# Keys scattered into place by DMA, and attention worked in pairs of heads

## The chip, the cores and the metric

The kernel runs on the 8 cores of one Trainium2 chip. Each core computes a quarter of one of the two sequences, and the cores don't talk to each other. The metric is the device time of the slowest core, in microseconds.

## The reference

Each of the 2 sequences has 1024 tokens of 256 numbers. Four layers follow each other, each conditioned on a 64-number vector:

```
L0  h = x * (scale * rsqrt(mean(x^2)));  val, gate = split(h @ up.T)
    x = x + quantise(val * gelu(gate)) @ ternary(down).T
L1  x = x + relu(x @ Wd_b.T + bd) @ Wu_b.T + bu         # Wd_b, Wu_b made from the condition
L2  a = gamma * rmsnorm(x) + beta;  q, k, v = a @ Wq.T, a @ Wk.T, a @ Wv.T   # 16 heads of 16
    x = x + alpha * (softmax(0.25 * q @ k.T) @ v) @ Wo.T ; then a gated MLP (silu) of 1024
L3  layer norm, scaled and shifted by the condition
```

Queries are needed for the core's own 256 tokens only (2 tiles of 128), keys and values for all 1024 tokens (8 tiles). Everything is float32; products are made of a high and a low half in the round format that TensorE takes (hi*hi + lo*hi + hi*lo).

## The kernel before, in words

Every engine's instruction list is written out by hand, and semaphores tie them together. Each list runs in order, so an instruction that waits holds back all behind it. Tokens come in three parts (SUBS): part 0 is tiles 0 to 3, part 1 tiles 4 and 5, part 2 tiles 6 and 7.

**Ahead of attention.** For each part, the adapter of L1 runs (adapter_down, relu, relu_low, adapter_up, x2), then squares2, the reciprocal root on POOL (sub_rstd), normed on DVE, turn_normed on PE, affine on ACT and the low halves (input_halves on DVE, AL on POOL for part 0). project(n) multiplies with the q, k and v weights. PROJ_BANKS lists nine products: eight of one token tile with the k and v weights together (6 matmuls of 512 columns), and one for the queries (Q_UNIT, 12 of 256 columns).

**Keys into stacks.** A score product needs, for two heads, the 64 rows of each: high, high and low halves of the keys, and ones. ACT (projected) writes high halves and v, DVE (projected_low) the low ones, into KT, with tokens on the partitions. PE then turns KT (turn, 4 transposes at a time, L1152), and ACT or DVE copies the bank to KS (L542, L805). TURNS lists 20 such turns, 16 for keys and 4 for queries. POOL fills the ones and zeros of KT (L411 to L433).

**Maxima.** Softmax needs the maximum of each row of scores. A unit M is one head, one tile of queries and up to 512 keys: PE makes scores (L1184) in a bank, DVE reduces them (L906, 512 elements). Of each of the 8 pairs of heads there are 8 such units; negate (L881) puts the minimum of the negated maxima into QT, and a unit T turns that pair's queries again (L1190, L641). EARLY = 2 pairs are done whole before the exponentials, AHEAD = 2 more for part 0, which makes 24 units; 40 units stand beside the exponentials, by the plan in attention_plan. The 24 are interleaved with turns on PE.

**Exponentials.** Four groups of four heads. In each of 16 steps of a group, PE makes scores transposed (L1342; four matmuls of 256 columns every second step), ACT takes the exponential of one 512 wide bank (L659), and PE weighs v with it (weigh, L1231, 16 records a call). Units O and W (L1199, L1195) and the last products follow. keep_warm (L1357, L1360) repeats products only after the exponentials. POOL splits the gated MLP's weights (ghRaw, ooRaw) beside them.

**The SP queue** issues all loads in order. After the projections (wait on proj_mm) come woRaw, ghRaw and ooRaw, L357 to L360.

## Time and profile before

| | us |
|---|---|
| three runs | 234.06, 232.29, 234.53; median 234.06 |
| span of the profiled execution, slowest core (core 3) | 231.8 |
| spans of the eight cores | 222.0 to 231.8 |
| PE busy | 202.7 (87%) |
| DVE busy | 142.6 (62%) |
| ACT busy | 107.2 (46%) |
| POOL busy | 59.2 (26%) |

The span goes from the first to the last instruction of a core. The time of the profiled execution itself isn't listed apart from the runs; what lies around the span is read as the 2.3 us between 231.8 and the median. Busy shares are means over stages with different limits, so the attention stage is read by stretches below.

### The profile page before, as it was taken

The page shows a single profiled execution, that of the slowest core. Times are in us where ns is not written, and L with a number is a line of the kernel's source. Part 1 is how long each engine was busy: PE and PEld are TensorE (multiplying, and loading weights), DVE is VectorE, ACT ScalarE, POOL GpSimd, SP SyncE. Part 2 cuts the span into 40 slices and gives each one's busy share as a digit, 9 for nine tenths or more (in the row PEclk, how much of TensorE's full clock was granted, in tenths as well). Part 3 has the DMA queues.
Part 4 walks back from the last instruction along what each step waited for, and adds up shares of the span by engine and source line. Part 5 has one row for each costly group of instructions (what it writes and reads, how often), then busy time and mean ns, then how long its engine had stood idle before and what let it go on. Part 6 is the DMA issues. An engine that isn't in the chain of part 4 may idle for free.

```text
span 231.8 us, 3871 instructions; the slowest of 8 cores (222.0 to 231.8 us)
## 1 busy us (share of the span) xinstructions
PE 202.7 (87%) x1529; PEld 146.0 (63%) x1529; DVE 142.6 (62%) x265; ACT 107.2 (46%) x217; POOL 59.2 (26%) x60
## 2 busy tenths in 40 slices
PE   4953799999999996997599989999999997989990
PEld 3931677766665762785488657666565644559990
...
DMA packets 7937, 28.42 MB, mean 123 GB/s; under 512 B 1008, under 2 KB 2480, under 8 KB 5616
## 3 DMA queue, kind: packets, MB, share of 16 engines
...
q14 instruction: 5, 0.04, 0.1%
...
## 4 chain that ended last, share of the span: by engine, by line
PE 55%; DMA 16%; DVE 15%; ACT 7%; issue 3%; SPq 2%; POOL 1%; POOLq 0%; DVEq 0%; ACTq 0%
PE PS L1019 11%; DMA ring<-in_genT 9%; DMA RAW<-in_upT 8%; PE PS L980 7%; PE PS L1184 6%; PE PS L1231 6%; PE PS L1386 5%; PE PS L1152 4%; PE PS L1038 4%; DVE NM L906 3%; ACT PT L659 3%; PE PS L1342 3%; PE PS L1060 2%; DVE wuL L694 1%; ACT QTS L566 1%
## 5 line engine op out<-in xcount | busy, mean ns | idle before, releaser
L906 DVE TENSOR_REDUCE NM<-PS 128x1 f32<-128x512 f32 (+1 forms) x64 | 41.4, 685 | 10.7 <-PE PS L1184 10.6
L659 ACT ACTIVATE PT<-PS 128x512 f32<-128x512 f32 x64 | 33.9, 618 | 4.9 <-PE PS L1342 4.7
L1019 PE MATMUL PS<-upH,HH 128*128 128x512 f32 x64 | 23.3, 447 | 7.3 <-ACT upH L551 4.6
L1184 PE MATMUL PS<-KS,QS 64*128 64x256 f32 (+1 forms) x96 | 24.5, 374 | 1.4 <-DVE NM L906 0.9
L559 ACT ACTIVATE HID<-PS,st 128x512 f32<-128x512 f32 x16 | 10.9, 688 | 30.6 <-PE PS L1019 23.9
L383 POOL TENSOR_SCALAR st<-st 128x4 f32<-128x4 f32 (+2 forms) x8 | 1.5, 192 | 87.4 <-ACT junk L475 29.1
L813 DVE SCALAR_TENSOR_TENSOR HID<-PS,st,HID 128x512 f32<-128x512 f32 x16 | 11.9, 747 | 18.0 <-PE PS L1019 18.0
L1019 PE MATMUL PS<-upH,HL 128*128 128x512 f32 x64 | 21.0, 411 | 0.0
L1019 PE MATMUL PS<-upL,HH 128*128 128x512 f32 x64 | 20.9, 409 | 0.0
L1038 PE MATMUL PS<-ring,cond 128*32 128x256 f32 x256 | 17.6, 400 | 3.0 <-DMA ring<-in_genT 3.0
L1184 PEld LDWEIGHTS PS<-KS,QS 64*128 64x128 f32 x96 | 13.6, 192 | 9.8 <-issue 5.8
L1019 PEld LDWEIGHTS PS<-upH,HH 128*128 128x128 f32 x64 | 11.7, 204 | 12.8 <-ACT upH L551 6.1
L1231 PE MATMUL PS<-PT,VS 128*32 128x256 f32 x256 | 17.1, 385 | 1.5 <-ACT OTS L647 1.1
L1342 PE MATMUL PS<-QS,KS 64*128 64x256 f32 x128 | 17.1, 311 | 0.9 <-ACT PT L659 0.9
L1019 PEld LDWEIGHTS PS<-upH,HL 128*128 128x128 f32 x64 | 13.0, 203 | 3.2
L1342 PEld LDWEIGHTS PS<-QS,KS 64*128 64x128 f32 x128 | 11.9, 185 | 4.5 <-ACT PT L659 2.5
L1019 PEld LDWEIGHTS PS<-upL,HH 128*128 128x128 f32 x64 | 12.5, 197 | 3.4 <-DVE upL L723 0.4
L1038 PEld LDWEIGHTS PS<-ring,cond 128*32 128x32 f32 x256 | 7.1, 112 | 10.3 <-DMA ring<-in_genT 4.5
L566 ACT ACTIVATE QTS<-PS 128x1024 bf16<-128x1024 bf16 x8 | 8.2, 1024 | 11.1 <-PE PS L1050 11.1
L1231 PEld LDWEIGHTS PS<-PT,VS 128*32 128x32 f32 x256 | 6.8, 109 | 7.4 <-ACT PT L659 2.8
L542 ACT ACTIVATE KS<-PS 128x512 fp32r<-128x512 f32 x15 | 8.8, 597 | 5.3 <-PE PS L1152 5.1
L723 DVE TENSOR_TENSOR upL<-RAW,upH 128x1024 fp32r<-128x1024 f32 x4 | 4.9, 1224 | 10.2 <-ACT upH L551 10.2
...
## 6 DMA issues: line engine op xcount, KB each, us to landing
...
```

The costliest lines, as they stand in the source:

```text
L559: nc.scalar.activation(HID[:, t % 2, half * W:(half + 1) * W], PS[:, (2 * u) % 3, :], ACT.Gelu, scale=rs0[:, t:t + 1]).then_inc(gelu_made, 1)
L566: nc.scalar.activation(QTS[:, v % 2, :, :].rearrange("p f n -> p (f n)"), PSB[:, 0:FF], ACT.Copy).then_inc(qt_read, 1)
L659: nc.scalar.activation(PT[:, e % PTS, :], PS[:, EXP_BANKS[e % 4], :], ACT.Exp, scale=0.25).then_inc(exp_made, 1)
L813: nc.vector.scalar_tensor_tensor(h, PS[:, (2 * u + 1) % 3, :], rs0[:, t:t + 1], h, ALU.mult, ALU.mult).then_inc(hid_made, 1)
L906: nc.vector.tensor_reduce(dst, src, AX.X, ALU.max, negate=True).then_inc(s1_read[bank], 1)
L980: mm = nc.tensor.matmul(dst, stationary[a], moving[b_], start=(first and n == 0), stop=(last and n == 2))
L1019: mm = nc.tensor.matmul(PS[:, n % 3, :], (HH, HL)[a][c][:, k, cols], (upH, upL)[b_][:, k, w:w + W], start=(a, b_, k) == (0, 0, 0), stop=(b ...
L1038: mm = nc.tensor.matmul(PS[32 * j:32 * j + 32, 4 + d // PIECES, 0:D], cond2[:, 32 * e:32 * e + 32], ring[:, d % RING, first:first + D], st ...
L1184: mm = nc.tensor.matmul(PS[:, bank, cols], QS[rows, p, P * a:P * a + P], KS[rows, p, keys], start=True, stop=True)
L1231: mm = nc.tensor.matmul(PS[32 * h:32 * h + 32, 7, 0:OWN], VS[:, kt, 4 * g + h, :], PT[:, (4 * J + h) % PTS, OWN * kk:OWN * kk + OWN], star ...
L1342: mm = nc.tensor.matmul(PS[:, EXP_BANKS[(e + j) % 4], OWN * kk:OWN * kk + OWN], KS[rows, p, P * kt:P * kt + P], QS[rows, p, :], start=True ...
L1386: mm = nc.tensor.matmul(PS[:, 5 + f % 3, OWN * vg:OWN * vg + OWN], (ghH, ghL)[a][:, k, ws], (A5H, A5L)[b_][:, k, :], start=(a, b_, k) == ( ...
```

## The change

- Keys are projected with the weight stationary, so they come out transposed: head dimensions on the partitions, tokens along the row (PROJ, kind K; values and queries have products of their own). Their halves go to KH (ACT) and KL (DVE). POOL puts the k weights' columns in another order when it splits them.
- SP copies KH (twice) and KL (once) into the rows of KS by DMA, six DMAs for each part of the tokens (scatter_keys, semaphores k_in). POOL sets all of KS to one before that (key_ones). The 16 turns of keys go, 4 turns of queries stay. SP's loads for later wait for all nine projections.
- The rows of a head are ordered by dimension, four to each, in QT and KS.
- A unit M holds both heads of a pair in two banks: one reduction of 1024 elements on DVE. AHEAD is 6: 20 of the 32 units come before the exponentials, 12 beside them. Up to there they use banks 2, 3 and banks 0, 1 in turn; beside the exponentials they all use banks 0, 1.
- A unit T turns four heads, once a group.
- An exponential covers 1024 elements in two banks, 32 in all, on banks 3, 4 and 5, 6. PT has 4 places of 1024.
- No product is added between the maxima; keep_warm stays where it was.

The diff, cut to its core:

```diff
-TURNS = (("Q", 0, 0, 2, 0, 0), ("K", 0, 0, 1, 1, 1), ("K", 0, 1, 1, 0, 0), ("K", 4, 0, 2, 5, 0),
-         ("K", 0, 2, 1, 1, 0), ("Q", 0, 2, 2, 0, 0), ("K", 0, 3, 1, 1, 0), ("K", 6, 0, 2, 4, 0),
-         ("K", 0, 4, 1, 5, 0), ("K", 0, 5, 1, 7, 0), ("Q", 0, 4, 2, 0, 0), ("K", 0, 6, 1, 6, 0),
-         ("K", 0, 7, 1, 1, 0), ("Q", 0, 6, 2, 4, 0), ("K", 4, 2, 2, 5, 0), ("K", 6, 2, 2, 7, 0),
...
+
+TURNS = ((0, 0, 0), (2, 1, 1), (4, 0, 0), (6, 1, 1))
...
+PLACES = (2, 0)
...
 TURN5_BANKS = (4, 6)
...
 
...
-    before = turned(0) + turned(1)
-    late = 3
...
+    turn = [("T", g, 0, 0) for g in range(GRP)]
+    steps = [[m[2][:1], m[2][1:], [], m[3][:1], [], m[3][1:], [], turn[1:2] + m[4][:1]],
+             [[], m[4][1:] + [("O", 0, 0, 0)], [], m[5][:1], [], m[5][1:], [], turn[2:3] + m[6][:1]],
+             [[], m[6][1:] + [("O", 1, 0, 0)], [], m[7][:1], [], m[7][1:], [], turn[3:]],
+             [[], [("W", 0, 0, 0)], [], [("O", 2, 0, 0)], [], [], [], []]]
...
+def unit_place(n):
+
+    if n < BESIDE:
+        return n % 2
+    return int(KINDS[n] == "M")
...
-            sp.wait_ge(proj_mm, 7)
+            def scatter_keys(u):
+
+                first, n = SUBS[u]
+                tokens = slice(P * first, P * (first + n))
+                made = (2, 4, 5)[u]
+                sp.wait_ge(ks_ones, RING)
+                for part, (src, sem_) in enumerate(((KH, high_made), (KL, low_made))):
+                    sp.wait_ge(sem_, made)
+                    for r in ((0, 1), (2,))[part]:
+                        for j in range(2):
+                            sp.dma_start(KS[SLOT * j + r:SLOT * j + SLOT:4, :, tokens].bitcast(F32),
+                                         src[:, j, tokens].bitcast(F32)).then_inc(k_in[u], 16)
+
+            for u in range(NS):
+                scatter_keys(u)
+
+            sp.wait_ge(proj_mm, len(PROJ))
...
-            nc.gpsimd.memset(QT[:, :, :, RANK:SLOT].bitcast(F32), 0.0).then_inc(qt_zeros, 1)
...
-            gp.wait_ge(xt_split, NC)
-            gp.wait_ge(value_mm, 8)
-            nc.gpsimd.memset(KT[:, 0:4, :, RANK:RANK + 1].bitcast(F32), 1.0)
-            nc.gpsimd.memset(KT[:, 0:4, :, RANK + 1:SLOT].bitcast(F32), 0.0).then_inc(kt_ones, 1)
...
+            def key_ones(s):
+                gp.wait_ge(gen_mm, 2 * PIECES - RING + s + 1)
+                nc.gpsimd.memset(KS[:, 2 * s:2 * s + 2, :].bitcast(F32), 1.0).then_inc(ks_ones, 1)
+
+            for s in range(RING - 1):
+                key_ones(s)
             gp.wait_ge(ld_qkv, 16)
-            halves(qkvH[:, :, :], qkvL[:, :, :], qkvRaw[:, :, :]).then_inc(qkvw_ready, 1)
+            for k in range(KD):
+                hi, lo = (w[:, k, 0:D].rearrange("c (j d p) -> c j d p", j=2, d=DH) for w in (qkvH, qkvL))
+                halves(hi, lo, qkvRaw[:, k, 0:D].rearrange("c (p j d) -> c j d p", j=2, d=DH))
+            halves(qkvH[:, :, D:], qkvL[:, :, D:], qkvRaw[:, :, D:]).then_inc(qkvw_ready, 1)
+            key_ones(RING - 1)
...
-            gp.wait_ge(qt_read, NT)
-            gp.wait_ge(y_mm, NT)
-            gp.wait_ge(value_mm, 2 * NT)
-            nc.gpsimd.memset(KT[:, 4:8, :, RANK:RANK + 1].bitcast(F32), 1.0)
-            nc.gpsimd.memset(KT[:, 4:8, :, RANK + 1:SLOT].bitcast(F32), 0.0).then_inc(kt_ones, 1)
...
-            gp.wait_ge(turn_mm, len(TURNS))
...
-                k = PS[:, bank, 0:D].rearrange("p (h d) -> p h d", d=DH).unsqueeze(2).broadcast_to([P, HEADS, 2, DH])
-                t = n - (n > Q_UNIT)
-                if t == 0:
-                    act.wait_ge(kt_ones, 1)
+                if kind == "K":
+                    dst, src = key_part(KH, n)
+                    nc.scalar.activation(dst, src, ACT.Copy).then_inc(high_made, 1)
+                elif kind == "V":
                     act.wait_ge(vs_ones, 1)
-                if t == 4:
-                    act.wait_ge(kt_ones, 2)
-                nc.scalar.activation(KT[:, t , :, 0:2 * DH].rearrange("p h (r d) -> p h r d", r=2), k,
-                                     ACT.Copy).then_inc(high_made, 1)
-                nc.scalar.activation(VS[:, t, :, 0:DH], PS[:, bank, D:2 * D].rearrange("p (h d) -> p h d", d=DH),
-                                     ACT.Copy).then_inc(v_made, 1)
-
-            def query_high():
-                act.wait_ge(proj_mm, Q_UNIT + 1)
...
             projected(0)
+            projected(1)
             x1_high(3)
-            query_high()
+            projected(2)
+            projected(3)
             affine(1)
             relu(2)
-            projected(2)
-            projected(3)
-            squares2(2)
             projected(4)
             projected(5)
+            squares2(2)
             turned(0)
-            affine(2)
             projected(6)
             turned(2)
+            affine(2)
             projected(7)
-            turned(3)
-            turned(4)
             projected(8)
-            for n in range(5, 8):
-                turned(n)
             act.wait_ge(tar_made, 1)
             nc.scalar.activation(l3add[:, :], l3add[:, :], ACT.Tanh).then_inc(tanh_made, 1)
...
+                        nc.scalar.activation(QS[:, 2 * p:2 * p + 2, :],
...
-                    e = 16 * g + s
-                    act.wait_ge(s2_mm, e + 1)
-                    if e % 4 == 0 and e >= PTS:
-                        act.wait_ge(pv_mm, e // 4 - 1)
-                    nc.scalar.activation(PT[:, e % PTS, :], PS[:, EXP_BANKS[e % 4], :], ACT.Exp, scale=0.25).then_inc(exp_made, 1)
-                    if s == 4 and g >= 1:
+                for s in range(8):
+                    e = 8 * g + s
+                    act.wait_ge(s2_mm, 2 * e + 2)
+                    if e % 2 == 0 and e >= PTS:
...
             projected_low(0)
+            projected_low(1)
             x1_low(3)
-            projected_low(Q_UNIT)
+            projected_low(3)
             relu_low(2)
             input_halves(1)
-            projected_low(2)
             x2(2)
-            projected_low(3)
-            projected_low(4)
+            projected_low(5)
             normed(2)
-            projected_low(5)
             turned(1)
+            turned(3)
             unit = [0]
 
...
                     n = unit[0]
...
                         else:
-                            dst, src = maximum[:, q:q + 1], PS[:, bank, :]
-                        nc.vector.tensor_reduce(dst, src, AX.X, ALU.max, negate=True).then_inc(s1_read[bank], 1)
-                        if (c, j) == (NS - 1, 1):
-                            dve.wait_ge(s1_read[bank], bank_uses(n))
+                            dst, src = NM2[:, p, c, 2 * q:2 * q + 2], PS[:, bank:bank + 2, :]
+                        nc.vector.tensor_reduce(dst, src, AX.X, ALU.max, negate=True).then_inc(s1_read[place], 1)
+                        if c == NS - 1:
+                            dve.wait_ge(s1_read[place], place_uses(n))
                             negate(p)
                     elif kind == "O":
-                        normalise(p, bank)
...
-            units(first_units[:2])
-            projected_low(6)
-            units(first_units[2:4])
+            units(first_units[1:2])
             projected_low(7)
-            units(first_units[4:5])
-            projected_low(8)
...
+            units(first_units[2:] + ahead_units + second_units + last_units + before)
             for g in range(GRP):
...
+                if kind == "K":
+                    for c in ((m,) if u == 0 else range(KD)):
+                        dst = PS[:, bank, 0:width[u]] if u == 0 else PS[:, bank, width[u] * c:width[u] * (c + 1)]
+                        cs = slice(P * c, P * c + P)
+                        for k in range(KD):
+                            mm = passes(dst, (qkvH[:, k, cs], qkvL[:, k, cs]), (AH[u][:, k, :], AL[u][:, k, :]),
+                                        k == 0, k == KD - 1)
+                else:
+                    cols = slice(2 * D, 3 * D) if kind == "Q" else slice(D, 2 * D)
+                    for i in range(2):
+                        a = P * (m + i - SUBS[u][0])
+                        ts = slice(a, a + P)
+                        for k in range(KD):
+                            mm = passes(PS[:, bank, D * i:D * i + D], (AH[u][:, k, ts], AL[u][:, k, ts]),
...
-                        rows, keys = slice(SLOT * j, SLOT * j + SLOT), slice(P * first, P * (first + tiles))
+                        keys = slice(P * first, P * (first + tiles))
                         for a in ((q,) if q >= 0 else range(OT)):
                             cols = slice(0, W) if q >= 0 else slice(P * tiles * a, P * tiles * (a + 1))
-                            mm = nc.tensor.matmul(PS[:, bank, cols], QS[rows, p, P * a:P * a + P],
-                                                  KS[rows, p, keys], start=True, stop=True)
-                    elif kind == "T":
-                        pe.wait_ge(neg_made, p + 1)
...
-                            src = QT[:, i, 2 * p:2 * p + 2, :].rearrange("p h e -> p (h e)").bitcast(F32)
-                            mm = nc.tensor.transpose(PS[:, bank, P * i:P * i + P], src, identF[:, :])
+                            for j in range(2):
+                                rows = slice(SLOT * j, SLOT * j + SLOT)
+                                mm = nc.tensor.matmul(PS[:, bank + j, cols], QS[rows, p, P * a:P * a + P],
+                                                      KS[rows, p, keys], start=True, stop=True)
+                                if cols.stop == W:
+                                    mm.then_inc(s1_mm, 1)
+                        continue
...
             turn_x1(3)
-            project(Q_UNIT)
+            project(2)
+            project(3)
             turn_normed(1)
             adapter_down(2)
-            project(2)
-            project(3)
+            project(4)
             adapter_up(2)
-            project(4)
             project(5)
             turn(0)
             turn(1)
-            turn_normed(2)
             project(6)
             turn(2)
-            turned_stacks(1)
+            turn(3)
+            turn_normed(2)
+            turned_stacks(len(TURNS) - 1)
+            pe.wait_ge(k_in[0], 96)
...
             project(7)
...
             project(8)
...
+            units(first_units[2:])
+            for n, u in enumerate(ahead_units + second_units + last_units):
+                if n == len(ahead_units):
+                    pe.wait_ge(k_in[1], 96)
+                if n == len(ahead_units + second_units):
+                    pe.wait_ge(k_in[2], 96)
+                units([u])
             units(before)
...
+            pe.wait_ge(low_made, 5)
+            pe.wait_ge(v_made, 4)
...
+                for s in range(8):
+                    e = 8 * g + s
+                    I, p = s // 2, 2 * g + s % 2
+                    if s == 0:
+                        t = turned_at["T", g]
+                        pe.wait_ge(s1_read[unit_place(t)], place_uses(t))
+                    if e >= 2:
+                        pe.wait_ge(exp_made, e - 1)
```

## Rows read from the trace of the kernel before

**Rows 1.** The trace in stretches of the attention stage: busy us, TensorE clock, DMA share, GB/s.

```profile
131.80:155.00 23.20, 22.35 (x117) 14.86 (x116) 16.38 (x29) 14.27 (x28) 3.17 (x3) 0.93 0.51 148
155.00:168.60 13.60, 13.06 (x134) 8.32 (x136) 12.08 (x23) 11.40 (x23) 13.14 (x8) 1.00 0.00 1
168.60:179.70 11.10, 10.68 (x124) 6.72 (x120) 9.22 (x18) 8.53 (x19) 10.81 (x7) 1.00 0.01 2
179.70:190.80 11.10, 10.68 (x127) 6.40 (x129) 6.45 (x14) 9.41 (x21) 3.17 (x4) 1.00 0.01 1
190.80:198.90 8.10, 6.46 (x90) 3.40 (x82) 0.92 (x3) 7.26 (x17) 0.00 (x0) 1.00 0.01 2
```

**Rows 2.** Groups by form, 92 to 205 us: busy us, mean ns, idle before.

```profile
L906 DVE TENSOR_REDUCE NM<-PS 128x1 f32<-128x512 f32 x32 | 21.1, 686 | 6.1 <-PE PS L1184 6.1
...
L820 DVE TENSOR_REDUCE st<-HID 128x1 f32<-128x1024 f32 x2 | 2.4, 1215 | 0.0
...
L659 ACT ACTIVATE PT<-PS 128x512 f32<-128x512 f32 x64 | 33.9, 618 | 4.9 <-PE PS L1342 4.7
...
L542 ACT ACTIVATE KS<-PS 128x512 fp32r<-128x512 f32 x15 | 8.8, 597 | 5.3 <-PE PS L1152 5.1
...
L566 ACT ACTIVATE QTS<-PS 128x1024 bf16<-128x1024 bf16 x2 | 2.0, 1025 | 3.7 <-PE PS L1050 3.7
...
L422 POOL MEMSET VS<- 128x2048 f32 x1 | 2.3, 2343 | 0.0
```

**Rows 3.** PE in order of time: start us, us, engine, line, operation.

```profile
118.82 0.28 PE L980 MATMUL PS<-qkvL,AH 128*128 128x256 f32 x1
...
118.94 0.28 PE L980 MATMUL PS<-qkvH,AL 128*128 128x256 f32 x1
...
131.80 0.50 PE L1184 MATMUL PS<-KS,QS 64*128 64x512 f32 x2
...
150.36 0.66 PE L1152 MATMUL PS<-identF,KT 128*128 128x128 f32 x4
...
150.94 0.49 PE L1184 MATMUL PS<-KS,QS 64*128 64x512 f32 x1
```

**Rows 4.** ACT in order of time.

```profile
120.33 1.09 ACT L533 ACTIVATE QT<-PS 128x512 fp32r<-128x512 f32 x2 [0.51 <-PE PS L980]
...
125.88 0.42 ACT L502 ACTIVATE junk<-X 128x256 f32<-128x256 f32 x1 [0.63 <-DVE X L771]
```

**Rows 5.** DVE in order of time.

```profile
127.92 1.42 DVE L779 TENSOR_SCALAR XN<-X,st 128x256 f32<-128x256 f32 x2
...
145.99 0.17 DVE L881 TENSOR_REDUCE QT<-NM 128x4 fp32r<-128x12 f32 x1
...
155.53 3.25 DVE L906 TENSOR_REDUCE NM<-PS 128x1 f32<-128x512 f32 x5 [0.32 <-PE PS L1184]
```

**Rows 6.** POOL in order of time.

```profile
101.39 0.19 POOL L383 TENSOR_SCALAR st<-st 128x4 f32<-128x4 f32 x1 [4.55 <-ACT junk L502]
```

**Rows 7.** DMA, landing time on the page; issue on the SP queue.

```profile
woRaw<-in_woT SPq DMA_DIRECT2D x1, 256.0 KB, 3.4
...
131.84 3.06 SPq L359 DMA_DIRECT2D ghRaw<-in_ghT  x4
```

**Rows 8.** PE in order of time, in the exponential stretch.

```profile
186.50 0.81 PE L1342 MATMUL PS<-QS,KS 64*128 64x256 f32 x8
187.24 0.44 PE L1190 MATMUL PS<-identF,QT 128*128 128x128 f32 x2
187.61 1.07 PE L1231 MATMUL PS<-PT,VS 128*32 128x256 f32 x16
188.61 0.50 PE L1342 MATMUL PS<-QS,KS 64*128 64x256 f32 x4
```

**Rows 9.** The trace in stretches around an idle gap of PE.

```profile
110.00:112.00 2.00, 0.00 (x0) 0.00 (x0) 1.97 (x2) 0.84 (x2) 1.55 (x2) 1.00 0.00 0
...
114.00:116.00 2.00, 2.00 (x11) 1.66 (x11) 0.69 (x1) 0.46 (x1) 0.00 (x0) 0.50 0.00 0
```

310 lines of the change are left out of this document (133 added, 177 removed), and 1 row of the table TURNS.

## The prediction

> **What bounds the kernel now.** I read the attention stage by stretches first [rows 1], then the engines' order of time in it. From the first maxima unit at 131.8 us to the first product for an exponential at 155.0 lie 23.2 us. PE is busy for 22.35 of them with 16 turns of keys, projections and scores, DVE for 16.4. The exponentials take 43.9 us, to 198.9: stretches of 13.6, 11.1, 11.1 and 8.1 for the four groups. In the second and third PE is busy 10.7 of 11.1 while ACT has 8.5 and 9.4: PE bounds them. In the fourth ACT is busy 7.3 of 8.1 and there are no maxima. The reader should see two stages, bound by PE in different ways; what comes before 116 and after 199 the change hardly touches.
>
> **Prices.** Half a thousand elements of maxima cost DVE 0.686 us, and a reduction of 1024 out of SBUF 1.215 [rows 2]. The trace has none of 1024 out of two banks. Five of 512 back to back take 3.25, so 0.65 each [rows 5]; overlap is some 0.04. I take 1.215 less that, 1.17, as it is the same operation on the same number of elements. The ends: 1.06 (the slope (1.215 - 0.686) / 512 alone, with no start) and 1.30 (twice 0.65). An ACT copy grows from 0.60 at 512 to 1.025 at 1024 elements [rows 2], 0.43 more. Exponentials of 512 take 0.618 and follow each other at about 0.50 (16 in the fourth stretch's 8.1, rows 1). So one of 1024 has a pace of 0.93, between 0.86 (twice 0.43) and 1.0 (twice 0.50).
>
> **Stage 1, to the first maximum: +3.2 us.** PE's columns are the same: six products of 512 or twelve of 256, at 0.12 each [rows 3], come to 1.4 us a product either way. But their order changes. Before, one product stood ahead of the queries', and ACT copied q at 120.3 [rows 4]. Now two of keys and one of values stand ahead, 2.8 us more, less 0.1 of waiting: 123.0. Behind these copies, in order, wait affine(1), relu(2), and on DVE the low halves of both, so adapter_up(2) and x2(2) are 2.2 to 2.7 later. squares2(2), at 125.9 before [rows 4], now stands behind projected(5) as well, whose product needs the halves of part 1 (127.4), runs 1.4 and is copied in 0.6: so it starts at 129.6. normed(2) moves from 127.9 [rows 5] to 131.6 and lasts 1.4. Then follow turned(1) on DVE (0.65), turn(3) on PE (0.5), turned(3) (0.65) and their signals. Units start at 135.0 instead of 131.8 [rows 3].
>
> SP's scatter must be in by then. KH is whole at 120.5 and KL at 121.2. Four loads were issued in 3.06 us, and 256 KB landed in 3.4 [rows 7]. The trace shows no copy within SBUF. Six of 256 KB take 3.06 x 6/4 + 3.4 = 8.0 if they overlap, and 6 x 3.4 = 20.4 if they don't. I take 8, since the loads of these rows do overlap; it lands by 129 and costs nothing. Without that cover it is a rival below. The Trainium skill's page "DMA: Bandwidth & Descriptors", in the section on the anatomy of one DMA, prices one at about 2.0 us and its bytes over 436 GB/s, which would be 5.6 us for these 1.57 MB: hidden too. Parts 1 and 2 are half as large and needed over 15 us after. The 12 DMAs and three waits behind them delay woRaw, ghRaw and ooRaw by some 10 us; they are first used on PE after 199, and POOL loses its wait for the last turn (155), so this costs nothing.
>
> POOL gets four memsets of the 2.34 us kind [rows 2] instead of small ones. Three fit ahead of the qkv load, while it waits for DMA. The fourth and some 1 us more for splitting in pieces fill 3.3 of the 4.55 us that POOL stood idle at 101.4 [rows 6]: nothing, and if that cover were gone, its excess would fall on normed(0).
>
> **Stage 2, first maximum to first exponential: 23.2 becomes 29.6, +6.4.** First unit, 0.6 until DVE starts, 1.2 on DVE, 1.3 for input_halves(2), 2.9 for two products of part 2 (24 x 0.12), 0.6 for the next unit: 6.6. The other 18 units follow at DVE's pace: 18 x 1.17 = 21.1. PE needs only about 0.43 for each, hidden under DVE in two places. Two small reductions (0.17, rows 5) with signals are 0.4. Turn of four heads (four transposes 0.58, rows 3), copy 0.60 and signals: 1.5. The 16 key turns that go (0.58 each, 9.3 us of PE) and 15 or so ACT copies of 0.60 were time of PE and ACT; with DVE now the bound, they buy nothing here. With 20 units at 1.06 or 1.30 it is 2.2 less or 2.6 more.
>
> **Stage 3, exponentials: 43.9 becomes 37.0, -6.9.** On PE four score matmuls cost 0.37 (eight from 186.50 to 187.24), weighing 1.00, two transposes 0.37 [rows 8], a unit of four 256 wide matmuls 0.37 like the scores. Group 0: 8 x 0.37 + 3 x 1.0 + 5 units 1.9 + turn 0.6 + 0.6 (two units in successive steps share one place, so the second waits for DVE) = 9.1. Group 1: 3.0 + 4.0 + 1.5 + 0.6 + 0.4 = 9.5. Group 2: 9.1. Group 3 goes by ACT: 8 x 0.93 + 0.4 + 0.4 of handing over = 8.2. Sum 35.9, and 1.1 where groups meet (a turn's copy sits behind an exponential, some 0.25 each) and for the handover of only two places. The same prices give 10.9 for group 1 of before, against 11.1. The gain is 16 fewer maxima of 512 on PE's list here (40 become 24: 3.0 us), and the first group, whose 13.6 us held DVE's busy 12.1 of maxima and the last turns.
>
> **Clock: +1.6.** After an idle gap (PE busy 0.00 from 110 to 112) the granted clock stood at 0.50, 1.2 GHz, from 114 to 116 [rows 9]. After the change PE is nearly idle twice around 132 to 138, and then the products of part 2 follow. In full at 1.2 GHz they cost 2.9 more; the row's 2 us at half cost 1.0. I take 1.6, nearer the row. During the maxima a slow PE (0.86 a unit) stays hidden under 1.17.
>
> **Sum.** 3.2 + 6.4 - 6.9 + 1.6 = +4.3 on a span of 231.8: 236.1, and with 2.3 around it 238.4, against a median of 234.06 (+1.9%).
>
> **Rivals.**
> *Clock stays low, 242.* PE streams for 0.43 of every 1.17 us over 21 us, so its clock may be low when the exponentials begin, where PE is the bound. For it: between 110 and 116 the drop followed little work. Against: in stretch 131.8 to 155.0, also with gaps, the mean was 0.93 [rows 1]. At half speed for 3 to 4 us of group 0 and through both products it adds 3.6. The Trainium skill, "TensorE: Matmul & The Clock Gate", section "HAM oscillation", says that recurring pauses between bursts make each burst start at the low clock; by that rule it is this case. Chance 0.10.
> *Scatter serial, 244.* At 20.4 us it lands at 140.9 and the first unit is 5.9 later. For it: nothing in the trace copies SBUF to SBUF, 16 partitions at a time. Against: 8.0 leaves 6 us of slack. Chance 0.07.
> *ACT sets the pace of the exponentials, 232.6 (not slower).* If PE always has scores ready, the stage is 32 x 0.93 + 3 x 0.6 + 3 x 0.4 = 32.8: 11.1 less in place of 6.9, and if the clock costs nothing, 231.8 + 9.6 - 11.1 = 230.3, +2.3. It decides once PE's work for two steps, 1.74 + a unit of 0.37, falls below 1.86. For it: group 3 of before ran at ACT's pace. Against: groups 1 and 2 were PE's. Chance 0.13.
>
> **Numbers.** The forecast has 0.70; its own range is 235 to 242 (reductions -2.2 to +2.6, clock 0 to 2.9, not all at once). What a measurement can tell from no change is about 1%: 231.7 to 236.4. Of the forecast 0.12 falls below 236.4; of the ACT case 0.07 falls below 231.7, with reductions at their lower end. So faster 0.07, same 0.06 + 0.12 = 0.18, slower 0.58 + 0.17 = 0.75. A range of 233.5 to 245 leaves out most of the ACT case and the worst of the scatter.
>
> **What would show it.** First unit near 135, first exponential near 164.7 with reductions of about 1.2 us back to back and PE waiting for them; 37 us from there to the last weighing; granted clock near 0.5 in the products of part 2. A first exponential before 160, or an exponential stage under 34 us, would make it wrong.

## The result, and the profile after

The changed kernel takes 244.95 us, the median of four runs (241.91 to 245.50), where the kernel before has 234.30 on the same chip. The ratio is 1.046, with a 95% interval of 1.039 to 1.054. The forecast was +1.9%; the direction was right, and the size was less than half of it. The time lies outside the 235 to 242 us that the prediction called its own range, and 0.05 us inside the wide one of 233.5 to 245. The profiled execution has a span of 240.1 us on core 3.

The table is read from PE's order of time on each of the 8 cores, and gives medians over them. Stage 1 goes from the first product of the projections to the first unit of maxima, stage 2 to the first score product of the exponentials, stage 3 to the start of the last weighing. What lies before and after is the same in all kernels within the noise of the loads (the part behind the last weighing is 32.9 to 33.0 everywhere), so the three stages hold the difference, which is 11.6 us in their medians for 10.65 in the time. Ratios are taken against the kernel before on the same chip; as the chips differ, times of two rows are not compared.

| kernel | stage 1 | stage 2 | stage 3 | sum | time, us | ratio (95%) |
|---|---|---|---|---|---|---|
| before | 15.70 | 22.30 | 43.84 | 81.8 | 234.3 | 1 |
| forecast (stage 2 with the clock's 1.6) | 18.9 | 30.3 | 36.9 | 86.1 | 238.4 | 1.019 |
| after | 19.91 | 31.39 | 42.12 | 93.4 | 244.95 | 1.046 (1.039 to 1.054) |
| e1_fill | 20.24 | 29.20 | 42.10 | 91.5 | 244.78 | 1.038 (1.027 to 1.049) |
| e2_o_later | 19.58 | 31.45 | 41.34 | 92.4 | 245.59 | 1.042 (1.031 to 1.052) |
| e3_order | 15.84 | 31.16 | 42.44 | 89.4 | 240.63 | 1.023 (1.016 to 1.031) |
| e4_ahead4 | 19.57 | 26.62 | 46.89 | 93.1 | 245.56 | 1.048 (1.040 to 1.055) |
| e5_fill_through | 20.09 | 29.78 | 40.19 | 90.1 | 242.91 | 1.036 (1.025 to 1.046) |
| e6_steps | 19.59 | 31.42 | 39.77 | 90.8 | 242.61 | 1.036 (1.027 to 1.044) |
| e7_all | 15.83 | 29.52 | 37.86 | 83.2 | 234.68 | 1.004 (0.997 to 1.011) |
| e8_scatter_alone | 19.58 | 23.65 | 46.88 | 90.1 | 242.18 | 1.035 (1.031 to 1.040) |
| e9_scatter_warm | 16.59 | 32.03 | 45.53 | 94.2 | 245.98 | 1.051 (1.045 to 1.056) |
| e10_all_between | 15.84 | 28.84 | 37.86 | 82.5 | 234.15 | 0.999 (0.995 to 1.002) |
| e11_fill_turns | 19.59 | 29.72 | 40.19 | 89.5 | 242.75 | 1.038 (1.032 to 1.045) |
| e12_scatter_turns | 15.83 | 23.24 | 43.56 | 82.6 | 234.63 | 0.999 by the medians, no interval |
| e13_turn_single | 16.70 | 28.33 | 46.51 | 91.5 | 241.59 | 1.035 (1.023 to 1.048) |
| e14_half_products | 15.82 | 30.04 | 46.34 | 92.2 | 244.14 | 1.049 (1.037 to 1.062) |

The forecast's row puts its changes on the medians before. Some executions of each kernel are slower by some per cent; the ratios leave them out, and the profiled ones of e2, e7 and e13 are of that kind. The stage 3 that e7 shows is the same within 0.02 us on all its cores, and is met again in e10; e2's and e13's stages are used as rough values.

The trace of after in stretches, on core 3; columns as in rows 1 (length, busy us of PE, weight load, DVE, ACT and POOL, then TensorE's clock, DMA share, GB/s). The exponentials begin at 164.7:

```profile
133.30:141.00 7.70, 5.48 (x31) 4.54 (x30) 4.31 (x7) 1.62 (x3) 0.00 (x0) 0.72 0.07 18
141.00:164.70 23.70, 14.25 (x50) 6.53 (x50) 20.79 (x20) 2.99 (x5) 16.35 (x11) 0.57 0.57 172
164.70:174.30 9.60, 8.71 (x80) 5.89 (x80) 4.29 (x5) 6.03 (x7) 9.31 (x7) 0.60 0.00 0
174.30:184.00 9.70, 8.52 (x110) 4.78 (x106) 5.20 (x8) 7.96 (x10) 4.41 (x4) 1.00 0.01 2
```

Against [rows 1] the maxima have changed hands: DVE is busy 20.8 of 23.7, where PE was busy 22.35 of 23.2. PE's clock is at half from 145.1 to 172.4 us, the last 7.7 us of it within the exponentials, where PE is the bound. Before, it stood at 1.00 there.

PE of after, in order of time (start, length, line and operation, count, idle time before and its releaser):

```profile
133.29 1.22 PE L1206 MATMUL PS<-KS,QS 64*128 64x512 f32 x4
...
136.96 0.27 PE L996 MATMUL PS<-AL,qkvH 128*128 128x256 f32 x1
...
138.66 0.41 PE L996 MATMUL PS<-qkvH,AL 128*128 128x256 f32 x1
...
143.06 0.50 PE L1206 MATMUL PS<-KS,QS 64*128 64x512 f32 x2 [1.07 <-DVE NM L927]
...
162.79 1.09 PE L1217 MATMUL PS<-identF,QT 128*128 128x128 f32 x4 [1.96 <-DVE QT L902]
164.66 0.80 PE L1351 MATMUL PS<-QS,KS 64*128 64x256 f32 x4 [0.78 <-ACT QS L667]
...
168.78 1.93 PE L1258 MATMUL PS<-PT,VS 128*32 128x256 f32 x16
...
179.68 0.41 PE L1226 MATMUL PS<-identF,OTS 128*128 128x128 f32 x2 [0.76 <-ACT OTS L673]
```

The products of part 2 start at full clock (about 0.12 us apart, as in rows 3) and end at half (0.21 apart). A weighing at 168.8 takes 1.93 us where [rows 8] have 1.07. At 179.7 PE waits for a copy that ACT does behind an exponential.

DVE of after: the maxima, and the low half of the queries.

```profile
121.72 1.08 DVE L817 TENSOR_TENSOR QT<-PS,QT 128x512 fp32r<-128x512 f32 x1 [3.49 <-ACT QT L565]
...
141.78 19.32 DVE L927 TENSOR_REDUCE NM<-PS 128x2 f32<-128x1024 f32 x17 [1.99 <-PE PS L1206]
```

ACT of after: the queries' copies, and exponentials.

```profile
119.63 2.06 ACT L565 ACTIVATE QT<-PS 128x512 fp32r<-128x512 f32 x2 [0.84 <-PE PS L996]
...
180.59 3.84 ACT L683 ACTIVATE PT<-PS 128x1024 f32<-128x1024 f32 x4 [1.05 <-PE PS L1351]
...
201.13 5.97 ACT L683 ACTIVATE PT<-PS 128x1024 f32<-128x1024 f32 x6
```

The page of after: two groups, and the scatter's DMAs (kilobytes, us from issue to landing; the last line is from its list of DMAs).

```profile
L927 DVE TENSOR_REDUCE NM<-PS 128x2 f32<-128x1024 f32 (+1 forms) x32 | 37.7, 1220 | 20.2 <-PE PS L1206 20.2
L683 ACT ACTIVATE PT<-PS 128x1024 f32<-128x1024 f32 x32 | 31.0, 1026 | 8.6 <-PE PS L1351 8.5
...
KS<-KH SPq DMA_DIRECT2D x4, 256.0 KB, 3.8
KS<-KH SPq DMA_DIRECT2D x8, 128.0 KB, 2.3
...
KS<-KL SPq DMA_DIRECT2D x2, 256.0 KB, 5.2
```

The queries' two copies take 2.06 us where [rows 4] have 1.09 for the same elements: q is now written to every fourth place of a head's rows, and no longer to 16 places in a row. A pair's reduction takes 1.22 alone and 19.32 / 17 = 1.14 in a row. Exponentials follow each other at (5.97 - 1.03) / 5 = 0.99.

### The profile page after: what moved, and what is told of

It is laid out like the page before. It is cut to its first block, busy times and chain, and to the rows that moved or that the text cites. A ratio compares the mean times of both kernels' runs of the same rounds, so it can differ in the third digit from the quotient of the medians.

```text
span 240.1 us, 3721 instructions; the slowest of 8 cores (235.4 to 240.1 us)
## 1 busy us (share of the span) xinstructions
PE 197.4 (82%) x1501; PEld 142.6 (59%) x1501; DVE 140.0 (58%) x230; ACT 94.0 (39%) x156; POOL 66.6 (28%) x64
## 4 chain that ended last, share of the span: by engine, by line
PE 49%; DVE 20%; DMA 12%; ACT 10%; SPq 4%; issue 3%; POOL 1%; POOLq 0%; DVEq 0%; ACTq 0%
DMA ring<-in_genT 12%; PE PS L1035 12%; DVE NM L927 11%; PE PS L996 10%; PE PS L1392 5%; ACT PT L683 5%; PE PS L1054 4%; PE PS L1258 3%; PE PS L1351 3%; PE PS L1076 3%; PE PS L1206 2%; SPq L354 2%; DVE XN L804 2%; PE PS L1066 1%; ACT QTS L596 1%
## 5 line engine op out<-in xcount | busy, mean ns | idle before, releaser
L927 DVE TENSOR_REDUCE NM<-PS 128x2 f32<-128x1024 f32 (+1 forms) x32 | 37.7, 1220 | 20.2 <-PE PS L1206 20.2
L683 ACT ACTIVATE PT<-PS 128x1024 f32<-128x1024 f32 x32 | 31.0, 1026 | 8.6 <-PE PS L1351 8.5
L1206 PE MATMUL PS<-KS,QS 64*128 64x256 f32 (+1 forms) x96 | 21.2, 505 | 7.6 <-DVE NM L927 7.6
L1206 PEld LDWEIGHTS PS<-KS,QS 64*128 64x128 f32 x96 | 10.6, 252 | 19.6 <-DVE NM L927 13.4
L1035 PE MATMUL PS<-upH,HL 128*128 128x512 f32 x64 | 20.8, 408 | 0.0
L1258 PE MATMUL PS<-PT,VS 128*32 128x256 f32 x256 | 18.1, 402 | 0.5 <-ACT PT L683 0.5
L1054 PE MATMUL PS<-ring,cond 128*32 128x256 f32 x256 | 16.5, 384 | 2.4 <-DMA ring<-in_genT 2.4
L1035 PEld LDWEIGHTS PS<-upH,HH 128*128 128x128 f32 x64 | 11.7, 202 | 11.1 <-issue 9.5
L1351 PE MATMUL PS<-QS,KS 64*128 64x256 f32 x128 | 14.1, 328 | 2.4 <-ACT QS L667 2.0
L1351 PEld LDWEIGHTS PS<-QS,KS 64*128 64x128 f32 x128 | 10.4, 211 | 5.7 <-ACT PT L683 1.9
L596 ACT ACTIVATE QTS<-PS 128x1024 bf16<-128x1024 bf16 x8 | 8.2, 1024 | 11.6 <-PE PS L1066 11.6
L845 DVE TENSOR_SCALAR HID<-HID,st 128x1024 f32<-128x1024 f32 x8 | 10.6, 1321 | 0.3
L667 ACT ACTIVATE QS<-PS 128x512 fp32r<-128x512 f32 x4 | 2.4, 598 | 20.7 <-PE PS L1217 20.5
```

The source lines that it names most:

```text
L596: nc.scalar.activation(QTS[:, v % 2, :, :].rearrange("p f n -> p (f n)"), PSB[:, 0:FF], ACT.Copy).then_inc(qt_read, 1)
L683: nc.scalar.activation(PT[:, e % PTS, :], PS[:, bank:bank + 2, :].rearrange("p b n -> p (b n)"), ACT.Exp, scale=0.25).then_inc(exp_made, 1)
L927: nc.vector.tensor_reduce(dst, src, AX.X, ALU.max, negate=True).then_inc(s1_read[place], 1)
L1035: mm = nc.tensor.matmul(PS[:, n % 3, :], (HH, HL)[a][c][:, k, cols], (upH, upL)[b_][:, k, w:w + W], start=(a, b_, k) == (0, 0, 0), stop=(b ...
L1054: mm = nc.tensor.matmul(PS[32 * j:32 * j + 32, 4 + d // PIECES, 0:D], cond2[:, 32 * e:32 * e + 32], ring[:, d % RING, first:first + D], st ...
L1206: mm = nc.tensor.matmul(PS[:, bank + j, cols], QS[rows, p, P * a:P * a + P], KS[rows, p, keys], start=True, stop=True)
```

## The experiments

The theory after this reading had four parts: the order of the projections costs stage 1; DVE's pace sets stage 2, plus a clock term; the low clock costs the first group of exponentials; and waits from where units are placed cost the second and third. The rivals were the scatter as the cause of stage 1, units beside exponentials as cheap, and the clock as harmless or as the whole of the loss.

**e1_fill.** Products that nobody reads, as long as the maxima last.

```diff
+            def fill(count):
+                for _ in range(count):
+                    nc.tensor.matmul(PS[:, 7, :], QS[:, 0, 0:P], QS[:, 0:2, :].rearrange("p a n -> p (a n)"),
+                                     start=True, stop=True)
...
+            fill(4)
             project(7)
...
                 units([u])
+                fill(2)
```

> The changed kernel with products of 512 columns into an idle bank added on PE: four ahead of the projections of part 2, two behind each maxima unit that comes before the exponentials (18 of them). Theory A (the low clock costs time): the clock stays at 2.4 GHz from the first unit on; the two projections take 2.9 us in place of about 4.0, the first group of exponentials about 10.5 us in place of 12.1, so the stretch from first unit to first score product is 30 us (31.4 before on most cores), from there to the last weighing 39.5 to 40.5 (42.1 to 42.5): ratio about 1.033 against 1.046. Rival (DVE sets the pace in the first group too, and PE is only late by coincidence): the clock rises and the stretches stay within 0.5 us, ratio 1.044 or more, or a little above if the fillers delay the units.

Stage 2 fell by 2.2 us to 29.20, somewhat more than expected, and stage 3, where about 2 us less were expected, didn't move. Core 2 of e1 in stretches:

```profile
140.00:150.00 10.00, 10.00 (x37) 4.24 (x36) 10.00 (x10) 0.00 (x0) 5.38 (x5) 1.00 0.91 253
150.00:160.00 10.00, 7.97 (x38) 3.94 (x38) 8.72 (x10) 0.40 (x1) 9.76 (x7) 1.00 0.34 118
160.00:170.00 10.00, 8.61 (x84) 5.79 (x88) 4.71 (x5) 6.61 (x8) 9.79 (x6) 0.66 0.01 2
```

PE of the same core where the maxima end:

```profile
158.93 0.63 PE L1222 MATMUL PS<-identF,QT 128*128 128x128 f32 x4 [1.53 <-DVE QT L902]
160.34 0.79 PE L1359 MATMUL PS<-QS,KS 64*128 64x256 f32 x4 [0.78 <-ACT QS L667]
```

The clock was full through the maxima and fell all the same: PE stood idle for 1.53 and 0.78 us about the queries' turn, its next products ran at half clock, and it stayed there to 167.1 us, about as far into the first group as in after. So e1 by itself doesn't price the low clock in stage 3.

**e5_fill_through** is e1 with six fillers before that turn and five behind it (and with another part of QS as their input):

```diff
+            fill(6)
             units(before)
+            fill(5)
```

> Fillers as in the first filler run, with six more ahead of the turn of the first four heads and five behind it, so that PE has work until the first score product. That run had the clock at 1.00 through the maxima and at 0.50 again from about 164 to 171 us, behind PE's idle 2 us at the turn, and its exponential stage stayed at 42.1. Theory A2 (the stage's first group pays for that second drop): the clock stays up, the first group takes 9.5 to 10 us in place of 11.5 to 12.1 and the stage 39.5 to 40.5; first unit to first score product stays at 29.2; ratio 1.025 to 1.03. Rival (the first group is bound by the exponentials and by DVE's reductions in one place, not by PE's clock): the clock rises and the stage still takes 41.5 or more.

Core 2 of e5 in stretches:

```profile
150.00:160.00 10.00, 9.94 (x43) 4.52 (x41) 10.00 (x10) 0.00 (x0) 8.91 (x7) 1.00 0.95 294
160.00:170.00 10.00, 8.55 (x73) 5.80 (x74) 6.13 (x9) 4.64 (x6) 9.78 (x7) 1.00 0.03 13
```

The clock is full throughout there, and on every core from 140 us on. Stage 3 is 40.19, 1.9 less than after, within what was expected. That is the price of the low clock among the exponentials.

**e11_fill_turns** is e5 with two turns (128x128, float32) for each filler product:

```diff
-                    nc.tensor.matmul(PS[:, 7, :], QS[:, 6, 0:P], QS[:, 6:8, :].rearrange("p a n -> p (a n)"),
-                                     start=True, stop=True)
+                    for i in range(2):
+                        nc.tensor.transpose(PS[:, 7, P * i:P * i + P], QS[:, 6, P * i:P * i + P].bitcast(F32), identF[:, :])
```

> As the run with fillers through to the exponentials, but each filler is two transposes of 128 by 128 float32 and not a product of 512 columns. The kernel before had transposes between its maxima and its clock stood at 0.93 there. If transposes hold the clock as products do: granted clock 0.95 or more through the maxima, exponentials 40.2 as there. If they don't: about 0.5 to 0.6 through the maxima as in the changed kernel, exponentials 42 or more.

Stages 2 and 3 are those of e5 (29.72 and 40.19), and on core 2 the clock is 1.00 from 134 us on. In this stream turns hold the clock as well as products do.

**e2_o_later** and **e6_steps** move units among the steps of the exponentials. e2 moves unit O by one step; e6 puts the maxima into even steps as well:

```diff
-    steps = [[m[2][:1], m[2][1:], [], m[3][:1], [], m[3][1:], [], turn[1:2] + m[4][:1]],
-             [[], m[4][1:] + [("O", 0, 0, 0)], [], m[5][:1], [], m[5][1:], [], turn[2:3] + m[6][:1]],
-             [[], m[6][1:] + [("O", 1, 0, 0)], [], m[7][:1], [], m[7][1:], [], turn[3:]],
+    steps = [[m[2][:1], [], m[2][1:], [], m[3][:1], m[3][1:], [], turn[1:2] + m[4][:1]],
+             [m[4][1:], [], [("O", 0, 0, 0)] + m[5][:1], [], m[5][1:], [], turn[2:3] + m[6][:1], []],
+             [m[6][1:], [], [("O", 1, 0, 0)] + m[7][:1], [], m[7][1:], [], turn[3:], []],
```

> The changed kernel with the unit O of groups 1 and 2 one step later (step 2 in place of step 1), nothing else. Theory B: PE waits 0.76 us for ACT's copy of the weighed values in each of these groups, ACT then stands idle 1.05 us; without that, groups 1 and 2 take 9.7 to 10.0 us each in place of 10.73, so the exponential stage is 1.5 to 2.0 us shorter, ratio 1.038 to 1.040. Rival (each group is bound by PE's work or by the handing over of two places): the wait moves elsewhere, the groups stay within 0.3 us of 10.7, ratio 1.045.

> The changed kernel with the units beside the exponentials at other steps: maxima at even steps, two steps apart, O at step 2 of groups 1 and 2, the turns for groups 2 and 3 at step 6 in place of 7 (so that ACT copies them before the last exponential of the group). Units, matmuls and banks are the same. Theory B2 (a third of the missing gain of the stage lies in where the units stand): the exponential stage falls from 42.1 to 39.5 to 40.5, with groups 1 and 2 at 9.5 to 9.8 in place of 10.7. Rival (the handing over between exponentials and score products over two places sets the groups): not under 41.3, which moving O alone gave.

Stage 3 is 0.8 shorter in e2, where 1.5 to 2.0 were expected, and 2.35 in e6, as expected, with the clock still low. That is the price of the waits. Where a unit's bank or its input comes from DVE or ACT, and the unit stands directly ahead of the scores of a step, PE's list stops and ACT is left without scores. PE of e10, which has e6's steps, in its second group:

```profile
172.44 0.50 PE L1361 MATMUL PS<-QS,KS 64*128 64x256 f32 x4
173.11 0.41 PE L1231 MATMUL PS<-identF,OTS 128*128 128x128 f32 x2 [0.16 <-ACT OTS L673]
173.45 0.50 PE L1211 MATMUL PS<-KS,QS 64*128 64x256 f32 x4
```

Unit O waits 0.16 us there, where it waited 0.76 in after.

**e3_order** puts the queries third among the projections, and lets the adapter of part 2 go ahead of the later ones, much as in the kernel before (on ACT affine(1), relu(2) and squares2(2), on DVE relu_low(2), x2(2) and normed(2), on PE adapter_down(2) and adapter_up(2) move up with it).

```diff
-PROJ = (("K", 0, 0, 0), ("K", 0, 1, 1), ("V", 0, 0, 5), ("Q", 0, 0, 7), ("V", 0, 2, 5),
+PROJ = (("K", 0, 0, 0), ("K", 0, 1, 1), ("Q", 0, 0, 7), ("V", 0, 0, 5), ("V", 0, 2, 5),
```

> The changed kernel with another order ahead of the maxima: queries are projected third, ahead of the first values; turn_normed(1), affine(1), relu(2) and input_halves(1) come ahead of ACT's two copies of q; squares2(2) ahead of the copies that follow. Theory C (the chain through part 2 was pushed back by the order, not by the amount of work or the scatter): the stretch from the first k product to the first maxima unit falls from 19.6 to 21.0 us to 15 to 16.5, ratio about 1.028. Rival D (the scatter of the keys, or PE's work, sets it): not under 19 us, and PE is seen to wait for the scatter; ratio 1.044 or more.

Stage 1 is 15.84, against 19.91 of after and 15.70 of before; the others stay. The whole of stage 1's loss was the order: the copies of q are as slow as in after, but affine(1) and relu(2) no longer stand behind them. The scatter is the same in e3 and lies beside the work.

**e4_ahead4** has AHEAD = 4, so that four more units go beside the exponentials, in a plan of steps laid out anew for them.

```diff
-AHEAD = 6
+AHEAD = 4
...
```

> The changed kernel with AHEAD = 4 in place of 6: 16 units of maxima before the exponentials and 16 beside them, in place of 20 and 12. Theory E (the maxima before the exponentials go at DVE's pace of 1.13 us a unit with PE and ACT waiting): the stretch to the first score product falls by 4 x 1.13 = 4.5 us to about 27; the exponentials gain four units at 0.37 to 0.43 each on PE, plus some waits for the single place, 2 to 3 us; net 1.5 to 2.5 us faster, ratio about 1.037. Rival (the single place of two banks makes the units beside the exponentials cost as much as DVE's time): the exponential stage grows by 4.5 us or more and the ratio is 1.046 or above.

Stage 2 is 4.8 shorter and stage 3 4.8 longer. DVE of e4, in the exponentials:

```profile
163.40 1.23 DVE L927 TENSOR_REDUCE NM<-PS 128x4 f32<-128x1024 f32 x1 [3.28 <-PE PS L1206]
165.53 1.23 DVE L927 TENSOR_REDUCE NM<-PS 128x4 f32<-128x1024 f32 x1 [0.92 <-PE PS L1206]
```

DVE is idle 0.92 us between two reductions that PE could have fed one behind the other in two places: beside the exponentials all maxima use banks 0 and 1, and PE may write the next pair only after DVE has read the last. By 4.8 / 4 a unit costs 1.2 there, as much as ahead of them, so moving them gains nothing either way. (The new steps may have a part in the 4.8; no run separates it.)

**e7_all** is e3, e5 and e6 together; **e10_all_between** is e7 with the maxima of part 0 between the two last products:

```diff
             project(7)
-            project(8)
             units(first_units[2:])
+            project(8)
```

> The changed kernel with the other projection order, the units at other steps and the fillers through to the exponentials, together. If the three are separate costs they add up: first k product to first unit 15.8, first unit to first score product 28 to 29.2, exponentials 37 to 38.5, sum 82 against 81.8 of the kernel before: ratio 0.995 to 1.01. Rival (they overlap, or stages hand their waits on): the sum is 84 or more and the ratio above 1.015.

> All three repairs in pairs, and the last two products of part 2 no longer back to back: two maxima units and more stand between them, so DVE has reductions while PE projects. In the run of the three repairs DVE stood idle 3.3 us there. Theory: first unit to first score product 27 to 28 in place of 29.5, the other stretches as in that run (15.8 and 37.9), sum 81, ratio 0.99 to 1.00 (1.004 there). Rival (the units in between need the places and PE's time in the same order): within 0.5 us of 29.5.

Stage 3 is 37.86 in both. From 42.12 that is 4.26 less, and 1.93 of e5 and 2.35 of e6 make 4.28: the two costs add. With stage 1 back, e10 comes to 0.999 of the kernel before. The sum of e7, 83.2, lies between the 82 expected of three separate costs and the 84 of the rival. Putting units between the two products took 0.7 us off stage 2, where 1.5 to 2.5 were expected. It is the best version with pairs, and it is no faster than the kernel before.

**e8_scatter_alone** has the projections and the scatter of after, with the units of single heads, the 64 exponentials and the plan of before:

```diff
-PTS = 4
+PTS = 8
...
-EXP_BANKS = (3, 5)
+EXP_BANKS = (4, 5, 6, 3)
...
-AHEAD = 6
+AHEAD = 2
...
+    return [("M", p, q, c, j) for c in chunks for q in ((0, 1) if SUBS[c][1] == 4 else (-1,)) for j in range(2)]
```

> Keys scattered by DMA, projections and order as in the changed kernel, but maxima and exponentials as in the kernel before: units of one head and one bank, AHEAD = 2, 24 units before the exponentials and 40 beside them, 64 exponentials of 512, PT of 8. Theory F (the pairs and the 20 units ahead cost the long stretch before the exponentials, not the scatter): first unit to first score product 21 to 23 us in place of 31.4, exponentials 43.5 to 44, first k product to first unit as in the changed kernel, 19.6 to 21: ratio about 1.015. Rival G (the scatter and its late products hold the maxima back themselves): over 26 us before the first score product and a ratio of 1.03 or more.

Stage 2 is 23.65, though PE has no key turns in it any more, and stage 3 is 46.88, 3 us longer than before with the same work. Core 2 of e8 in stretches:

```profile
134.00:140.00 6.00, 5.47 (x22) 4.69 (x22) 3.36 (x8) 0.60 (x1) 0.00 (x0) 0.50 0.00 0
140.00:150.00 10.00, 8.51 (x27) 5.34 (x25) 7.97 (x13) 2.38 (x4) 3.76 (x4) 0.67 0.81 216
150.00:160.00 10.00, 9.48 (x34) 5.55 (x33) 7.11 (x13) 3.41 (x8) 9.76 (x7) 0.50 0.64 205
160.00:170.00 10.00, 10.00 (x73) 5.89 (x72) 6.02 (x12) 4.93 (x12) 9.78 (x6) 0.60 0.00 0
```

So the loss of the clock is not a matter of pairs alone. It came with the version that has no key turns on PE's list, but e8 differs from the kernel before in more than that: the projections are others and in another order, and on each core PE waits 1.97 us ahead of the last turns of stage 1 and again 0.74 to 0.78 us at two of the first units, where before has no wait longer than 0.57 at that time. The forecast for e8, 21 to 23 and 43.5 to 44, missed both stages.

**e9_scatter_warm**, **e12_scatter_turns**, **e13_turn_single** and **e14_half_products** are e8 with e3's order and a filler after each unit of a single head: a product of 512 columns, two turns, one turn, a product of 256 columns. Four such fillers also stand ahead of the projections of part 2. e9's loop:

```diff
+            for n, u in enumerate(first_units[4:] + second_units + last_units + ahead_units[:2] + before + ahead_units[2:]):
...
+                units([u])
+                fill(1)
```

> Scatter with maxima and exponentials as in the kernel before (one head, one bank), the other projection order, and one 512 column filler product behind each maxima unit ahead of the exponentials, four ahead of the projections of part 2. In the run of the scatter alone the clock stood at 0.50 from 136 to 170 us and the exponentials took 46.9. Theory H (the turns of keys had kept PE's clock up; what the scatter loses is the clock, not work): exponentials 43.8 again, first unit to first score product 21 to 22.5, first k product to first unit 15.8, sum 81.5 against 81.8 of the kernel before, ratio 0.99 to 1.00. Rival (the exponentials of this form lose 3 us for another reason, the missing waits for late turns or the changed places): they stay at 46 to 47, ratio about 1.02.

> As e9 (scatter in one hop, single-head units of maxima, order of projections of before), but each filler between the units is two turns of 128x128 float32 in place of one product of 512 columns. In e9 TensorE had no idle time from 136 to 158 us, yet its clock fell to 0.50 at 142 and stayed there. Theory that it is what kind of work fills the place (the key turns that the scatter took away had kept the clock, and turns as fillers kept it in e11): the clock stays near 1.00 in 134 to 170 us on core 2, stage 2 about 22 to 24 us, stage 3 about 43.8, ratio 0.99 to 1.01. Rival, that single-head units this dense with nothing but TensorE as the bound lose the clock whatever stands between them: clock near 0.50 from 142 us on again, stage 3 near 45.5, stage 2 28 to 32, ratio 1.03 to 1.05.

> As e12, with one turn of 128x128 float32 after each unit in place of two. In e12 a unit and its two turns took 0.80 us of TensorE (0.43 + 0.37), with VectorE's reduction at 0.65 to 0.80 behind it. With one turn it is 0.61, so VectorE at 0.65 to 0.70 becomes the bound. Theory that turns in the stream are what keeps the clock: it stays near 1.00 on core 2 from 134 to 170 us, stage 2 is 24 x 0.1 = 2.4 us shorter than e12's 23.2, so 21 to 22, stage 3 43.6, ratio 0.985 to 0.995. Rival, that in e12 it was the lack of any gap: the clock falls to 0.50 in 140 to 165 us, stage 2 is 23 to 26, stage 3 45 to 47, ratio 1.01 to 1.04.

> As e9, with each filler a product of 256 columns in place of 512 (about 0.21 us in place of 0.43, the length of one turn of e13), so that TensorE's list is 0.64 us a unit where it was 0.86, and only the kind of work differs from e13. Theory that turns in the stream are what keeps the clock, and products between single-head units do not: the clock on core 2 falls to 0.50 at some time in 138 to 150 us and stays there to about 165 us, as in e9, stage 2 25 to 30 us, stage 3 about 45.5, ratio 1.02 to 1.04. Rival, that e9 lost its clock by being a list of products without a gap: the clock stays near 1.00, stage 2 is 21 to 23, stage 3 43.8, ratio 0.985 to 1.00.

Core 2 in stretches, first of e9, which has the product:

```profile
134.00:140.00 6.00, 6.00 (x26) 3.52 (x25) 4.02 (x6) 2.98 (x5) 0.00 (x0) 1.00 0.48 130
140.00:150.00 10.00, 9.62 (x23) 5.01 (x22) 5.56 (x11) 0.00 (x0) 6.13 (x5) 0.59 0.91 216
150.00:160.00 10.00, 10.00 (x18) 4.49 (x17) 3.90 (x6) 0.77 (x2) 9.26 (x7) 0.50 0.31 127
```

Core 1 of e9, whose exponentials begin at 156.0, falls to half at 137.2 and is back at full at 150.8:

```profile
137.00:150.00 13.00, 13.00 (x28) 6.95 (x28) 6.57 (x11) 0.33 (x1) 10.12 (x8) 0.51 0.79 257
150.00:156.00 6.00, 6.00 (x18) 2.64 (x16) 3.81 (x6) 0.44 (x2) 5.84 (x4) 0.93 0.00 0
```

Then core 2 of e12, with two turns:

```profile
134.00:140.00 6.00, 6.00 (x27) 3.33 (x26) 4.84 (x8) 2.39 (x4) 0.00 (x0) 1.00 0.58 140
140.00:150.00 10.00, 10.00 (x47) 5.70 (x47) 7.83 (x15) 0.77 (x2) 7.39 (x6) 1.00 0.90 315
```

Then of e13, with one turn:

```profile
138.00:142.00 4.00, 4.00 (x17) 2.36 (x16) 4.00 (x7) 1.39 (x2) 0.00 (x0) 1.00 0.63 168
142.00:146.00 4.00, 1.75 (x7) 1.01 (x6) 1.40 (x3) 0.00 (x0) 0.67 (x1) 0.64 0.50 155
146.00:150.00 4.00, 4.00 (x11) 2.23 (x11) 2.61 (x6) 0.00 (x0) 3.78 (x5) 0.50 0.92 293
```

PE of the same core of e13, where it first needs the keys of part 2 (the four units of part 1 stand just before, without a wait):

```profile
144.68 0.79 PE L1208 MATMUL PS<-KS,QS 64*128 64x256 f32 x2 [2.25 <-DMA KS<-KL]
```

Core 7 of e13, where the clock fell at 141.1 us and PE's only wait near it, of 0.34 us, came at 145.6:

```profile
134.00:140.00 6.00, 5.76 (x35) 4.29 (x34) 4.21 (x9) 2.38 (x4) 0.00 (x0) 1.00 0.25 70
140.00:150.00 10.00, 9.66 (x27) 5.58 (x27) 6.62 (x12) 0.61 (x2) 3.63 (x4) 0.55 0.75 206
```

And core 2 of e14, with the smaller product:

```profile
134.00:138.00 4.00, 3.85 (x14) 2.36 (x13) 3.31 (x5) 0.00 (x0) 0.00 (x0) 0.75 0.87 248
138.00:142.00 4.00, 4.00 (x10) 2.65 (x11) 2.28 (x5) 0.00 (x0) 3.22 (x4) 0.50 0.88 229
```

e9 lost the clock with PE's list full: on all eight cores PE has no idle time in the 7 us before the fall. Its ratio is 1.051 for an expected 0.99 to 1.00. Two of its cores also settle what the 3 us of e8's stage 3 are. On cores 1 and 7 the clock was back before the exponentials began, and their stage 3 is 43.59 and 43.54, against 43.84 in the kernel before; on the six others it is 45.4 to 46.3. So the longer stage 3 is the low clock, and not the places or the missing turns.

With two turns (e12) the stages came as its theory had them. The clock stayed at 1.00 on all cores through stage 2, which is 23.24 (core 2 has a short drop, from 155.4 to 158.8, within the exponentials); stage 3 is 43.56, and the kernel is as fast as before by its median (234.63 against 234.82). With one turn (e13) all eight cores fell to half for 24 to 31 us. On core 2 the fall, at 143.1, came within a wait of 2.25 us for the last copy of part 2's low halves. That wait is not the cause in general: core 4 fell without one, and on cores 0, 1, 3, 5 and 7 the fall came before it. e14 fell on all cores too, on core 2 at 136.0 with no wait in the 7 us before.

So both theories of the last two runs fell in part. Turns did not hold the clock in e13. Nor did a full list of products decide it: e14, with half of e9's filler, lost the clock too, while e5, with more filler around pairs, kept it.

What is settled is less than a cause. Without key turns and without fillers the clock was lost in pairs (after) and in single heads (e8); two turns to each unit brought it back for single heads (e12), one turn or one product did not. That the key turns by themselves had held it is not shown, as no run takes them away and changes nothing else. The price is read from stage 3, which is 3.3 us longer in e8 than in e12 and 2.9 in e13. Stages 2 and 3 together are 66.8 in e12, 70.5 in e8 and 74.8 in e13, but the last two differ in their fillers as well. Which property of the stream decides the clock stays open.

## Why the prediction missed

**Prices.** The reduction was put at 1.17 us and comes in a row at 1.14. The exponential's pace was put at 0.93 and is 0.99, near the upper end of 1.0. The four memsets, POOL's pieces and the later loads cost nothing that a trace shows, as forecast. The scatter's first six DMAs were issued from 117.0 us on, and the last of them landed 8.9 us later, for a forecast of 8.0 and the 5.6 that the prediction gives beside it. The first unit came at 133.3, and e3 shows that the scatter costs stage 1 nothing. The rival of a serial scatter is out. For single heads it isn't free: in e13 PE waits up to 2.25 us for the last copy of part 2, which took 5.3 us to land where its like take 2.4.

**Stage 1** was forecast at +3.2 and came to +4.2. The mechanism, an order of projections that makes all behind the queries late, was right (e3). The term that was too small is the copies of q, priced as before. On core 3 their start was put 6.4 us behind the first product of the projections (123.0 less 116.6), and was 7.3; the two copies and the low half were then to take 1.09 and 0.69, and took 2.06 and 1.08. squares2(2) was forecast at 13.0 and came at 14.9. On core 3 the whole stage grew by 5.8. The new order of a head's rows is paid there, in copies that write with a stride.

**Stage 2** was forecast at +6.4 and the clock's 1.6, 31.2 on core 3, and measured at 31.37. Two cores of the same execution check the split: core 2 and core 6 ran the products of part 2 at full clock, and their stage 2 is 29.63 and 29.64, against the forecast's 29.6 without the clock term, so the clock cost 1.8 there, for a forecast of 1.6. (The medians say +9.1 for +8.0, since core 3 of before had 23.20 for a median of 22.30: its clock stood at half from 140.9 to 144.3 us.) With the fillers of e1 it is 29.20. DVE set the pace and PE waited for it, as said.

**Stage 3** was forecast at -6.9 and came to -1.7; this is the step that failed. On core 3 the groups start at 164.66, 176.75, 187.48 and 198.21, and the last weighing at 207.16. That is 12.1, 10.7, 10.7 and 8.95 for the forecast's 9.1, 9.5, 9.1 and 8.2 (and 1.1 between them). Of the 5.2 missing in the medians, 1.9 is the low clock (e5), 2.35 waits of PE for single units (e6), and 0.9 remains in e7 and e10, where the exponential's pace is one part. The sum of PE's work for a group was near the truth: in groups 1 and 2 PE is busy for 9.4 and 9.0 us, for a forecast of 9.5 and 9.1. What it left out is that a list in order waits: those groups last 10.7. The formula gave group 1 of before 10.9 for 11.1, and was trusted for the new plan; but the units of before went round three banks (0, 1, 2) beside the exponentials, and the new maxima have one place of two banks.

**The clock.** The case *clock stays low* had a chance of 0.10 and a price of 3.6. It happened, on all cores, and cost 1.9 in stage 3. The weighing against it was wrong: the mean of 0.93 over 131.8 to 155.0 [rows 1] was read as proof against gaps, but PE was busy for 22.35 of those 23.2 us, with 16 turns of keys among the units, which the change takes away; and the mean holds the drop at 140.9. In after PE waits 1.07, 0.63 and 0.64 us for DVE ahead of scores that take 0.50, and is at half clock from 145.1 on. The Trainium skill, "TensorE: Matmul & The Clock Gate", section "HAM oscillation", has it of waits for DMA that are longer than the bursts of matmuls between them that each burst then starts at the low clock. The trace of after agrees with that, with waits for DVE of 0.63 to 1.07 us between scores of 0.50. The falls of e9, on core 2 at 141.8 us, had no pause before them, so pauses are not the only way to lose the clock.

**The sum.** With the terms that were mis-sized put right (1.0 in stage 1, 5.2 in stage 3), 238.4 becomes 244.6, against 244.95. Part of this closeness is luck, as the forecast starts from core 3 and these terms from medians: the medians of the three stages alone grew by 11.6 us, and the time by 10.65.

**The other side.** That ACT sets the pace of the exponentials was given 0.13. In after ACT is busy 7.96 of 9.70 us from 174.3 to 184.0, and what ends its waits is PE (1.05 us ahead of 180.59). It isn't so, not even in e10, whose stage 3 is 37.86 and not 32.8.
